# An attention and feed-forward block on one core: all heads take their four query tiles from the fourth to the first

## The chip, the cores and the metric

The kernel runs on one core of a Trainium2 chip. The metric is the device time of one execution in microseconds (us), lower is better.

## What is computed

Eight sequences of 512 tokens and 512 features go through an adaptive layernorm, a causal attention with 16 heads and low-rank queries and keys, a second layernorm and a feed-forward with eight gated low-rank experts. All is float32.

```python
h = _layernorm(x, axis=-1) * (1 + ca) + sa
# attention on h
kv_c = x @ W_kvd + b_kvd
q_c = x @ W_qd + b_qd
q = jnp.concatenate([queries_c, queries_r], axis=-1)
k = jnp.concatenate([keys_c, keys_r], axis=-1)
scores = jnp.einsum('bhqd,bhkd->bhqk', q, k) * scale
causal = jnp.triu(jnp.ones((s, s), dtype=bool), k=1)
scores = jnp.where(causal[None, None], jnp.float32(-1000000000.0), scores)
probs = jax.nn.softmax(scores, axis=-1)
ctx = jnp.einsum('bhqk,bhkd->bhqd', probs, values)
return ctx @ W_o + b_o
# then
x = x + ga * attention
h = _layernorm(x, axis=-1) * (1 + cb) + sb
x = x + gb * ffn(h)   # base product, top-2 of 8 experts of rank 16
```

## The kernel before

The batch entries are taken one after the other. The 512 queries of a head are four tiles of 128 rows (i or t = 0 to 3). Since the mask is causal, tile i has scores against (i + 1) x 128 keys only, so the tiles cost 1, 2, 3 and 4 blocks. Every product is done in three float32r passes (`three`, lines 312 to 314): each operand is split into a high and a low part, and high x high, high x low and low x high are added in PSUM.

For each head and tile the work goes through four engines:

- `score(j, i)` on TensorE (PE): three passes against the latent keys and two against the rotary part (lines 312 to 314, 406, 407), into bank `sk[i]`. It waits for the low part of the head's query (`qa`) and, at the first tile, for the transfers of `pack`.
- VectorE (DVE) takes the row minimum with the mask added (L1266) and forms the bias `nb` (L1269). ScalarE (ACT) takes the exp with row sums (L936). DVE takes the reciprocal (L1277), and GpSimd (POOL) multiplies the row by it (`normalise`, L1781).
- `turn(j, i)`: PE transposes the i + 1 blocks of the row (L418), ACT copies the high part out (L943), DVE subtracts for the low part (L1283) and with that frees the bank.
- `context(n, j)`: PE multiplies the turned rows with the latent values, over all four tiles, and waits for the low part of the last turn.

`query`, `spin` (rotary products), `feature` (transposes of the normed input), `latent` and `project` are further PE steps. All of them, and `turn` and `context`, take the next of four PSUM banks `mb0` to `mb3` in rotation; `m_bank` waits until DVE has freed it. A query goes from PE to ACT (L898, high part) and DVE (L1206, low part). A feature goes to ACT twice (L905, L908) and then to DVE (L1204). L931 on ACT and L1776 on POOL or L1239 on DVE split the rotated queries and keys of the next group.

The order of the work is written out by hand, engine by engine, in the functions `group` and `batch` of each engine. Each engine works in its own order and waits on semaphores. A group n is four heads, h0 = 4n to h0 + 3, and a batch has four groups: a first one, two middle ones and a last one, with different fillers. A group is written as four sections. Section j turns head j, scores head j + 1 (section 3 scores head 0 of the next group), runs a later query and fillers, and ends in `context(n, j)`. The query that section 1 runs, `query(h0 + 3)`, is needed by `score(3, ...)` in section 2; `query(h0 + 4)` of section 2 by `score(0, ...)` in section 3; `query(h0 + 5)` by the next group.

After the last group come the projections, the second layernorm, the experts, the base product (`base`, into the banks `sk`) and the output.

SyncE issues the transfers: the weights, and `pack`, which brings the rotated parts of one head in place (L792, L793) when they are split and the head two before is scored.

## Time and profile before

| | |
|---|---|
| runs (us) | 2096.25, 2100.14, 2100.39; median 2100.14 |
| profiled execution | 2098.68 us, of which the profile's span is 2096.8 us |
| PE busy | 2015.1 us (96%), 10860 matmuls |
| PE weight loads busy | 1685.4 us (80%) |
| DVE, ACT, POOL busy | 1409.5, 849.0, 806.5 us (67%, 40%, 38%) |
| mean granted TensorE clock | 0.989 |
| chain that ended last | PE 82%, DVE 10%, ACT 4%, DMA 2% |

The profile names an instruction by its line, engine, operation and tiles (written <- read). A matmul is listed from its start to the modelled end of its results, so two that follow each other overlap. In brackets behind a row of the timeline stands the idle time of its engine ahead of it and what ended it.

### The profile page before, as it was taken

How to read it: one execution, taken by the hardware profiler on the slowest of the kernel's cores; microseconds unless marked ns; L12 is line 12 of the kernel's file. 1: busy time of each engine (PE TensorE's matmuls, PEld its weight loads, DVE VectorE, ACT ScalarE, POOL GpSimd, SP SyncE). 2: the span in 40 equal slices, each digit the busy share in tenths (PEclk: the TensorE clock that was granted, in tenths of full speed). 3: DMA queues.
4: the chain of work that ended last, by engine and by line, in shares of the span. 5: the costliest groups of instructions: out<-in, count | busy, mean ns of one | idle time of the engine just before them, and what ended most of it. 6: DMA issues, size and time to landing. Idle time of an engine off the chain costs nothing.

```text
span 2096.8 us, 31380 instructions
## 1 busy us (share of the span) xinstructions
PE 2015.1 (96%) x10860; PEld 1685.4 (80%) x10860; DVE 1409.5 (67%) x4077; ACT 849.0 (40%) x2155; POOL 806.5 (38%) x889
## 2 busy tenths in 40 slices
PE   5889999999999999999999999999999999999987
PEld 1448888888878888888878888788887888788876
DVE  4457667676776666776676767776667767766654
ACT  2325433354434444254433444244442544334431
POOL 2124434444244442444244442444434542444422
PEclk9999999999999999999999999999999999999998
DMA  8977553565554653575635654546635655456541
GB/s 323 370 260 190 160 150 130 162 154 155 164 176 118 185 150 126 153 179 146 171 124 150 161 155 153 177 131 172 162 130 149 166 154 165 136 150 156 153 142 58
DMA packets 111668, 344.06 MB, mean 164 GB/s; under 512 B 13954, under 2 KB 14114, under 8 KB 109464
## 3 DMA queue, kind: packets, MB, share of 16 engines
q1 hardware_dynamic: 108360, 330.95, 54.7%
q0 software_dynamic: 3152, 11.10, 1.4%
q8 instruction: 89, 1.46, 0.3%
q14 instruction: 67, 0.55, 0.1%
HBM read 211.90 MB, written 29.43 MB: 115 GB/s over the span
## 4 chain that ended last, share of the span: by engine, by line
PE 82%; DVE 10%; ACT 4%; DMA 2%; issue 1%; POOL 0%; SPq 0%; POOLq 0%; DVEq 0%
PE mb L312 17%; PE mb L314 16%; PE mb L313 16%; PE mb L418 6%; PE sk L312 5%; PE sk L314 5%; PE sk L313 5%; PE sk L407 3%; PE sk L406 3%; DVE pT L1283 1%; DMA acc<-in_wmod 1%; PE mb L484 1%; ACT pr L936 1%; DVE sk L1266 1%; ACT mb L905 1%; DVE acc L1333 1%
## 5 line engine op out<-in xcount | busy, mean ns | idle before, releaser
L1781 POOL TENSOR_TENSOR pr<-pr,rsm 128x128 f32<-128x128 f32 (+3 forms) x512 | 368.6, 720 | 872.2 <-DVE rsm L1277 865.7
L936 ACT ACTIVATE pr<-sk,nb 128x128 f32<-128x128 f32 (+3 forms) x512 | 270.2, 528 | 419.2 <-DVE nb L1269 418.6
L1283 DVE TENSOR_TENSOR pT<-mb,pT 128x128 fp32r<-128x128 f32 (+3 forms) x512 | 236.1, 483 | 52.3 <-ACT pT L943 48.6
L1266 DVE CUSTOM_DVE_ANT_0 sk<-sk,cst 128x128 f32<-128x128 f32 (+3 forms) x512 | 248.6, 486 | 2.9 <-PE sk L407 2.9
L943 ACT ACTIVATE pT<-mb 128x128 fp32r<-128x128 f32 (+3 forms) x512 | 203.3, 437 | 96.6 <-PE mb L418 87.9
L418 PE MATMUL mb<-cst,pr 128*128 128x128 f32 x1280 | 202.6, 276 | 8.4 <-POOL pr L1781 6.6
L312 PE MATMUL sk<-kvT,qa 128*128 128x128 f32 (+3 forms) x512 | 190.3, 372 | 9.9 <-DVE hT L1204 6.4
L1206 DVE SCALAR_TENSOR_TENSOR qa<-mb,qbias,qa 128x512 fp32r<-128x512 f32 x128 | 95.0, 746 | 129.9 <-ACT qa L898 129.9
L418 PEld LDWEIGHTS mb<-cst,pr 128*128 128x128 f32 x1280 | 149.0, 141 | 28.0 <-DVE pT L1283 7.3
L312 PE MATMUL mb<-pT,kvr 128*128 128x512 f32 (+3 forms) x512 | 160.8, 314 | 10.1 <-DVE pT L1283 10.1
L314 PE MATMUL mb<-pT,kvr 128*128 128x512 f32 (+3 forms) x512 | 165.8, 324 | 0.0
L314 PE MATMUL sk<-kvT,qa 128*128 128x128 f32 (+3 forms) x512 | 165.7, 324 | 0.0
L313 PE MATMUL mb<-pT,kvr 128*128 128x512 f32 (+3 forms) x512 | 165.5, 323 | 0.0
L407 PE MATMUL sk<-kk,q 128*128 128x128 f32 (+3 forms) x512 | 165.4, 323 | 0.0
L313 PE MATMUL sk<-kvT,qa 128*128 128x128 f32 (+3 forms) x512 | 165.0, 322 | 0.0
L406 PE MATMUL sk<-kk,q 128*128 128x128 f32 (+3 forms) x512 | 164.6, 322 | 0.0
L898 ACT ACTIVATE qa<-mb,qbias 128x512 fp32r<-128x512 f32 x128 | 87.8, 686 | 166.2 <-PE mb L314 165.8
L312 PE MATMUL mb<-qcT,wp 128*128 128x512 f32 x384 | 154.7, 403 | 0.0
L1269 DVE TENSOR_SCALAR nb<-nmx,cb 128x1 f32<-128x1 f32 x512 | 139.9, 273 | 18.5
L314 PE MATMUL mb<-qcT,wp 128*128 128x512 f32 x384 | 152.2, 396 | 0.0
L313 PE MATMUL mb<-qcT,wp 128*128 128x512 f32 x384 | 152.0, 396 | 0.0
L1776 POOL TENSOR_TENSOR rr<-rr 128x512 fp32r<-128x512 f32 x108 | 140.7, 1323 | 28.7 <-ACT rr L931 28.7
(215 smaller groups left out, 4900.6 us busy)
## 6 DMA issues: line engine op xcount, KB each, us to landing
kk<-rr SPq DMA_DIRECT2D x256, 256.0 KB, 4.7
wvo<-wvo_d SPq DMA_DIRECT2D x32, 2048.0 KB, 8.1
wp<-wp_d SPq DMA_DIRECT2D x129, 384.0 KB, 4.5
q<-rr SPq DMA_DIRECT2D x256, 128.0 KB, 3.9
wr<-wr_d SPq DMA_DIRECT2D x33, 768.0 KB, 5.8
xn<-in_x SPq DMA_DIRECT2D x16, 1024.0 KB, 9.2
pT<-base_d SPq DMA_DIRECT2D x8, 2048.0 KB, 7.8
rr<-in_heads_w SPq DMA_DIRECT2D x16, 576.5 KB, 7.1
```

Source lines behind the costliest of these rows:

```text
L312: nc.tensor.matmul(o, a[HI], b[HI], start=first, stop=False, skip_group_check=True)
L313: nc.tensor.matmul(o, a[HI], b[LO], start=False, stop=False, skip_group_check=True)
L314: return nc.tensor.matmul(o, a[LO], b[HI], start=False, stop=last, skip_group_check=True)
L406: nc.tensor.matmul(ps, q2[:, j % 2, q], kk[:, j % 2, HI, 0:w], start=False, stop=False, skip_group_check=True)
L407: nc.tensor.matmul(ps, q2[:, j % 2, q], kk[:, j % 2, LO, 0:w], start=False, stop=True, skip_group_check=True).then_inc(s_full, 1)
L418: mm = nc.tensor.transpose(ps[:, k * P:(k + 1) * P], pr[:, j % 2, o + k * P:o + (k + 1) * P], idf)
L936: nc.scalar.activation(pr[:, j % 2, o:o + w], sk[i][:, 0:w], ACT.Exp, bias=nb[:, j % 2, i:i + 1], scale=-1.0, accum_out=sm[:, j % 2, i:i + ...
L943: nc.scalar.activation(pTv[:, HI, 0:i + 1, i * P:(i + 1) * P], mb[pl.slot("m")][:, 0:w].rearrange("p (k n) -> p k n", n=P), ACT.Copy).then ...
L1266: nc.vector.tensor_tensor_reduce(ps, ps, maskt[:, S - w:S], -SCALE, 3.0e38, ALU.add, ALU.min, nmx[:, j % 2, i:i + 1]).then_inc(s_min, 1)
L1283: nc.vector.tensor_tensor(pTv[:, LO, at[0], at[1]], mb[pl.slot("m")][:, 0:w].rearrange("p (k n) -> p k n", n=P), pTv[:, HI, at[0], at[1]], ...
L1776: nc.gpsimd.tensor_tensor(dst[LO], tmp[:, kind, half, :], dst[HI], ALU.subtract).then_inc(rot_lo, 1)
L1781: nc.gpsimd.tensor_tensor(pr[:, j % 2, o:o + w], pr[:, j % 2, o:o + w], rsm[:, j % 2, i:i + 1].broadcast_to([P, w]), ALU.mult).then_inc(p_ ...
```

## The change

Tiles are taken in the order 3, 2, 1, 0 wherever they were taken 0, 1, 2, 3: scores, softmax, turns, the base product, the second layernorm's output and the stores. The order of the other steps around them is written anew on all engines. In the middle and last groups the turns stand in two pairs, (3, 2) and (1, 0), where they were (0, 1), 2 and 3. The waits ask for the same counts in the new order; ahead of the experts' last product PE now waits for both halves of `midT` at once. The diff of PE's part, shortened:

```diff
+TILES = tuple(reversed(range(NT)))
...
-                if i == 0:
+                if i == TILES[0]:
...
-                    pe.wait_ge(y_mul, pl.at("y", i + 1))
+                    pe.wait_ge(y_mul, pl.at("y", TILES.index(i) + 1))
...
 
-                turn(0, 0)
-                turn(0, 1)
+                turn(0, 3)
+                turn(0, 2)
                 if first:
-                    turn(0, 2)
-                    turn(0, 3)
+                    turn(0, 1)
+                    turn(0, 0)
                     query(h0 + 2)
-                    for i in range(NT):
+                    for i in TILES:
                         score(1, i, after_y=True)
                     spin(n + 1, QQ, 1)
                 elif not last:
+                    score(1, 3)
+                    spin(n + 1, KK, 0)
+                    score(1, 2)
+                    turn(0, 1)
+                    turn(0, 0)
+                    spin(n + 1, KK, 1)
+                    score(1, 1)
                     score(1, 0)
-                    score(1, 1)
-                    spin(n + 1, KK, 0)
-                    turn(0, 2)
-                    score(1, 2)
-                    spin(n + 1, KK, 1)
-                    turn(0, 3)
-                    score(1, 3)
                     query(h0 + 2)
...
 
-                turn(1, 0)
-                turn(1, 1)
-                score(2, 0)
+                turn(1, 3)
+                turn(1, 2)
+                score(2, 3)
                 if last and more:
                     pe.wait_ge(ln_xn, pl.at("xn"))
                     feature(0)
-                score(2, 1)
-                if not first and not last:
-                    spin(n + 1, QQ, 1)
-                elif last and more:
-                    feature(1)
                 elif last:
                     project(0)
-                turn(1, 2)
+                elif not first:
+                    spin(n + 1, QQ, 1)
                 score(2, 2)
                 if last and more:
+                    feature(1)
+                turn(1, 1)
+                turn(1, 0)
+                score(2, 1)
+                if last and more:
                     feature(2)
-                turn(1, 3)
-                score(2, 3)
+                score(2, 0)
                 if not first and not last:
                     project(0)
                 query(h0 + 3)
...
                 feature(3)
                 if more:
+                    score(0, 2)
                     score(0, 1)
-                    score(0, 2)
-                    score(0, 3)
+                    score(0, 0)
                 pe.wait_ge(ff_in, pl.at("batch") * 16 + 16)
                 for t in range(NT):
                     ps = m_bank()
...
-                    pe.wait_ge(s_exp, pl.at("s", t + 1))
+                    pe.wait_ge(s_exp, pl.at("s", TILES.index(t) + 1))
...
-                base(0)
-                base(1)
+                base(3)
+                base(2)
...
-                    if t % 2 == 0:
-                        pe.wait_ge(m_free, pl.at("m", t // 2 - 1))
+                base(0)
+                pe.wait_ge(m_free, pl.at("m"))
+                for t in TILES:
...
-                for t in range(NT):
-                    sp.wait_ge(y_done, NT * b + t + 1)
+                for k, t in enumerate(TILES):
```

Of ACT's part, section 1:

```diff
+                turn(3)
+                turn(2)
                 if first:
+                    score(2, 3)
+                    turn(1)
                     turn(0)
+                    spun(n + 1, KK)
+                    score(2, 2)
+                    score(2, 1)
+                    spun(n + 1, QQ)
+                    score(2, 0)
+                    query(h0 + 3)
...
+                elif more:
+                    feature(0, 0)
+                    score(2, 3)
+                    feature(1, 0)
+                    turn(1)
+                    turn(0)
+                    score(2, 2)
+                    feature(2, 0)
                     score(2, 1)
-                    turn(3)
-                    spun(n + 1, KK)
+                    score(2, 0)
                     query(h0 + 3)
+                    feature(3, 0)
...
-                    spun(n + 1, QQ)
-                    score(2, 3)
```

The built programs show the new order at the three places that matter most. Line numbers of PE's part are higher by one after the change. First PE at the start of a batch, section 0 of the first group: four turns and the first matmul of `query(h0 + 2)`, which fill the banks `mb1`, `mb2`, `mb3`, `mb0` and again `mb1`. Before:

```order
L418 MATMUL mb1<-cst,pr 128x128
L418 MATMUL mb2<-cst,pr 128x128 x2
L418 MATMUL mb3<-cst,pr 128x128 x3
L418 MATMUL mb0<-cst,pr 128x128 x4
L312 MATMUL mb1<-qcT,wp 128x512
```

After:

```order
L419 MATMUL mb1<-cst,pr 128x128 x4
L419 MATMUL mb2<-cst,pr 128x128 x3
L419 MATMUL mb3<-cst,pr 128x128 x2
L419 MATMUL mb0<-cst,pr 128x128
L313 MATMUL mb1<-qcT,wp 128x512
```

The bank that the query takes over holds the turned tile of one block before, and that of four blocks after.

Then ACT in section 1 of the first group (pT is a turn, sk a tile's exp, rr the split of rotated parts, qa the query). Before:

```order
L943 ACTIVATE pT<-mb0 128x128
L943 ACTIVATE pT<-mb1 128x2x128
L936 ACTIVATE pr,sm<-sk0,nb 128x128
L943 ACTIVATE pT<-mb2 128x3x128
L936 ACTIVATE pr,sm<-sk1,nb 128x256
L943 ACTIVATE pT<-mb3 128x4x128
L931 ACTIVATE rr<-rr 128x512 x2
L898 ACTIVATE qa<-mb0,qbias 128x512
L936 ACTIVATE pr,sm<-sk2,nb 128x384
L931 ACTIVATE rr<-rr 128x512 x2
L936 ACTIVATE pr,sm<-sk3,nb 128x512
```

After:

```order
L943 ACTIVATE pT<-mb0 128x4x128
L943 ACTIVATE pT<-mb1 128x3x128
L936 ACTIVATE pr,sm<-sk3,nb 128x512
L943 ACTIVATE pT<-mb2 128x2x128
L943 ACTIVATE pT<-mb3 128x128
L931 ACTIVATE rr<-rr 128x512 x2
L936 ACTIVATE pr,sm<-sk2,nb 128x384
L936 ACTIVATE pr,sm<-sk1,nb 128x256
L931 ACTIVATE rr<-rr 128x512 x2
L936 ACTIVATE pr,sm<-sk0,nb 128x128
L898 ACTIVATE qa<-mb0,qbias 128x512
```

The query moves from ahead of the exps of the third and fourth tile to behind all four exps and both pairs of L931.

Last, ACT in section 1 of the last group, from the first feature to the query. Before:

```order
L905 ACTIVATE mb2<-mb2,modb 128x512
L908 ACTIVATE hT<-mb2 128x512
L936 ACTIVATE pr,sm<-sk0,nb 128x128
L905 ACTIVATE mb3<-mb3,modb 128x512
L908 ACTIVATE hT<-mb3 128x512
L936 ACTIVATE pr,sm<-sk1,nb 128x256
L943 ACTIVATE pT<-mb0 128x3x128
L905 ACTIVATE mb1<-mb1,modb 128x512
L908 ACTIVATE hT<-mb1 128x512
L943 ACTIVATE pT<-mb2 128x4x128
L936 ACTIVATE pr,sm<-sk2,nb 128x384
L898 ACTIVATE qa<-mb3,qbias 128x512
```

After:

```order
L905 ACTIVATE mb2<-mb2,modb 128x512
L908 ACTIVATE hT<-mb2 128x512
L936 ACTIVATE pr,sm<-sk3,nb 128x512
L905 ACTIVATE mb3<-mb3,modb 128x512
L908 ACTIVATE hT<-mb3 128x512
L943 ACTIVATE pT<-mb0 128x2x128
L943 ACTIVATE pT<-mb1 128x128
L936 ACTIVATE pr,sm<-sk2,nb 128x384
L905 ACTIVATE mb2<-mb2,modb 128x512
L908 ACTIVATE hT<-mb2 128x512
L936 ACTIVATE pr,sm<-sk1,nb 128x256
L936 ACTIVATE pr,sm<-sk0,nb 128x128
```

The query follows as the next row (L898, again from `mb3`). In both orders it takes `mb3` over from the second feature; ahead of that feature ACT now has the exp of the fourth tile, and before it had that of the first.

## Rows read from the trace of the kernel before

**Rows 1.** Part 1 of the page: busy time, share of the span, instructions.

```profile
PE 2015.1 (96%) x10860; PEld 1685.4 (80%) x10860; DVE 1409.5 (67%) x4077; ACT 849.0 (40%) x2155; POOL 806.5 (38%) x889
```

**Rows 2.** PE's waits, 160 to 2000 us: in total, times, longest.

```profile
PE mb L312 <- DVE pT L1283: 7.9, 15, 0.6
```

**Rows 3.** Timeline, start of a batch: start, duration, engine, line, tiles [idle before <- releaser].

```profile
643.05 1.25 PE L418 MATMUL mb<-cst,pr 128*128 128x128 f32 x10
...
644.29 0.47 PE L312 MATMUL mb<-qcT,wp 128*128 128x512 f32 x1
...
645.07 0.40 PE L312 MATMUL mb<-qcT,wp 128*128 128x512 f32 x1
645.30 0.40 PE L313 MATMUL mb<-qcT,wp 128*128 128x512 f32 x1
```

**Rows 4.** Groups by line and form: busy us, mean ns | idle before.

```profile
L936 ACT ACTIVATE pr<-sk,nb 128x512 f32<-128x512 f32 x128 | 88.1, 688 | 125.4 <-DVE nb L1269 125.4
L943 ACT ACTIVATE pT<-mb 128x512 fp32r<-128x512 f32 x128 | 76.2, 596 | 9.8 <-PE mb L418 8.7
L931 ACT ACTIVATE rr<-rr 128x512 fp32r<-128x512 f32 x128 | 73.8, 631 | 50.5 <-POOL rr L1770 49.2 <-DMA kk<-rr 0.9 <-PE sk L509 0.3
L936 ACT ACTIVATE pr<-sk,nb 128x128 f32<-128x128 f32 x128 | 47.0, 367 | 146.1 <-DVE nb L1269 145.6
...
L1269 DVE TENSOR_SCALAR nb<-nmx,cb 128x1 f32<-128x1 f32 x512 | 139.9, 273 | 18.5
L1283 DVE TENSOR_TENSOR pT<-mb,pT 128x512 fp32r<-128x512 f32 x128 | 87.4, 683 | 11.5 <-ACT pT L943 11.5
L1266 DVE CUSTOM_DVE_ANT_0 sk<-sk,cst 128x512 f32<-128x512 f32 x128 | 87.4, 683 | 1.1 <-PE sk L407 1.1
```

**Rows 5.** Timeline, first group of a batch, from `context(n, 0)` on.

```profile
651.75 0.40 PE L312 MATMUL mb<-pT,kvr 128*128 128x512 f32 x1
...
660.24 0.69 ACT L898 ACTIVATE qa<-mb,qbias 128x512 fp32r<-128x512 f32 x1 [1.15 <-PE mb L314]
...
660.97 0.75 DVE L1206 SCALAR_TENSOR_TENSOR qa<-mb,qbias,qa 128x512 fp32r<-128x512 f32 x1 [1.34 <-ACT qa L898]
...
662.18 0.31 PE L312 MATMUL sk<-kvT,qa 128*128 128x128 f32 x1
...
662.67 1.28 DVE L1239 TENSOR_TENSOR rr<-rr 128x512 fp32r<-128x512 f32 x2
...
665.29 0.63 PE L418 MATMUL mb<-cst,pr 128*128 128x128 f32 x4 [0.51 <-POOL pr L1781]
...
669.80 0.47 PE L312 MATMUL mb<-pT,kvr 128*128 128x512 f32 x1 [0.63 <-DVE pT L1283]
```

**Rows 6.** Timeline, last group of a batch: second feature, the query, a turn.

```profile
802.11 0.75 ACT L905 ACTIVATE mb<-mb,modb 128x512 f32<-128x512 f32 x1
...
803.52 0.69 DVE L1204 TENSOR_TENSOR hT<-mb,hT 128x512 fp32r<-128x512 f32 x1 [0.15 <-ACT hT L908]
...
804.56 0.39 PE L312 MATMUL mb<-qcT,wp 128*128 128x512 f32 x1
...
810.90 0.55 PE L418 MATMUL mb<-cst,pr 128*128 128x128 f32 x3 [0.16 <-DVE hT L1204]
```

**Rows 7.** Stretches: length, busy us (x) of PE, PEld, DVE, ACT, POOL; PEclk, DMA, GB/s.

```profile
144.40:147.80 3.40, 1.47 (x10) 1.06 (x9) 2.18 (x4) 0.00 (x0) 2.46 (x2) 1.00 0.90 186
148.20:151.50 3.30, 3.30 (x12) 2.92 (x11) 1.99 (x10) 1.69 (x6) 1.01 (x2) 0.53 0.92 256
...
853.00:858.00 5.00, 4.01 (x23) 2.54 (x22) 4.22 (x11) 2.77 (x5) 0.90 (x2) 1.00 1.02 238
```

**Rows 8.** PE's waits, 0 to 158 us (first row) and 2000 to 2060 us.

```profile
PE mb L418 <- POOL pr L1781: 2.5, 2, 1.9
...
PE mb L312 <- DVE pT L1283: 2.2, 2, 1.5
...
PE sk L312 <- DVE qa L1206: 0.9, 1, 0.9
```

More of the change, by code:

```diff
@@ L1006, in _ @@
             pl.done("spin", "spin", "spin")
-            for i in range(NT):
+            for i in TILES:
                 score(0, i)
@@ L1627, in group @@
-                    if last and more:
-                        feature(3)
-                    elif last:
-                        project(1, n % NG == 1)
-                context(n, 1)
+                    project(1, fresh)
+                context(n, 1)
+                turn(3)
+                turn(2)
+                score(3, 3)
+                score(3, 2)
+                reciprocal(3, 3)
+                if last and not more:
+                    project(2, fresh)
+                turn(1)
```

435 lines of the change are left out of this document (209 added, 226 removed).

## The prediction

> **What bounds the kernel now.** I read the head of the page first: TensorE (PE) is busy for 2015.1 of 2096.8 us [rows 1]. A busy share can hide bubbles, so I went on to the starts in its timeline. Matmuls of 512 columns last 0.40 us but start 0.23 us apart [rows 3], so each overlaps the next, and a stall costs its idle time plus about 0.16 us. The ten transposes of 128 columns took 1.25 us, some 0.11 us apart and the last 0.27 us long [rows 3]. Then the waits of PE: outside the opening and the last batch, the largest entry is 15 waits of `context` for the low part of a turned tile, 7.9 us in all [rows 2]. So the PE queue is the path, its content does not change, and only its waits can move the time. What matters is where in PE's order something arrives late, now and after.
>
> In the timeline of one batch (the other full ones look the same) the two middle groups have no idle time on PE worth the name. The waits stand in section 2 of the first group (section j turns head j and scores the next): `turn(2, 3)` waits 0.51 us for POOL's normalise, and `context(n, 2)` 0.63 us for the turned fourth tile [rows 5]; with the overlap, 0.67 and 0.79 us. In section 2 of the last group `turn(2, 2)` waits 0.16 us for a bank [rows 6], about 0.3 us with the overlap, and other small waits make some 0.2 us more there.
>
> **What the change does, step by step.** No matmul is added or removed; spans of 512, 384, 256 and 128 columns only change places. The groups of transposes fall from three to two in most heads, which I cost at nothing: a matmul after transposes starts early and lasts longer, and the sum of the two spacings stays the same. The price lies in what ACT and DVE do, in order, between PE's steps.
>
> 1. *First group, section 0: a bank.* The ring has four banks of `mb`. Four turns fill them, and the `query` behind them takes the bank of the first turn. That was the tile of one block; now it is the tile of four. The turn ends 0.6 us after it starts (three spacings and one length of a transpose), then 0.60 us on ACT and 0.68 us on DVE [rows 4], with 0.04 us at each handover: 2.0 us. The query started 1.24 us after the first transpose [rows 3]. **+0.8 us** per batch, eight times.
>
> 2. *First group, section 1 into 2: the query behind four exps.* Before, ACT took `query(h0 + 3)` ahead of the scores of tiles 3 and 4; its low part started on DVE at 660.97, ended at 661.72, and PE's scores started at 662.18 [rows 5]: 0.46 us to spare. Now the query is ACT's last piece of section 1, behind all four exps and all four L931 copies, as the order above shows. I count from the end of `context(n, 0)` on PE. ACT's and DVE's parts of the context and of two turns keep DVE busy until 2.4 us. Min, its read-out and the bias of the widest tile (0.68 and 0.27 at the two ends, 1.0 in all) end at 3.4; its exp of 0.69 and the read-out of its sums at 4.3; two small turns 4.65; two L931 copies, 0.52 us apart, 5.7; the exp of 384 columns 6.35. DVE then does a reciprocal and the 256-column min, 7.25; exp 7.8; two L931 copies 8.85; exp of 128 columns (0.37 and read-out) 9.3; query 0.69 and its low part 0.75, 10.7 [rows 4, 5]. PE gets to `score(3, 3)` at 8.8: before, it came from the start of `context(n, 0)` to the scores of section 2 in 10.4 us without a wait (651.75 to 662.18 [rows 5]); of this the first context is 1.9 and its last result 0.16, and seven transposes now stand where three stood, 0.4. **+1.9 us** per batch.
>
> 3. *First group, section 2 into 3: the same again.* From the end of that low part: reciprocal and two DVE subtractions L1239 [rows 5] 1.3, context and two turns 1.7, min and bias 1.0, exp 0.9, two turns 0.4, exp 0.65, reciprocal and min 0.9, exp 0.6, min 0.65, exp 0.45, query and low part 1.35: 9.9 us. PE needs one section's work between the two scores: the 10.4 us less one context and three transposes, 8.3 us. **+1.55 us**. No project stands in this section to cover it.
>
> 4. *The old stalls there go*: the fourth tile's exp is now the first of the section, so its normalise is done long before its turn, and the turn ahead of `context` is one block, with a score and a query behind it. **-1.46 us**. Steps 1 to 4: +2.8 us, in eight batches **+22.4 us**.
>
> 5. *Middle groups*: nothing. Spins and projects add 2.1 us of PE work per section or more, and in the same count the low part of each query ends 0.9 us or more ahead of its scores. The gap bounds this from below (no gain is possible where PE never waits); one late query per group of the size of step 2, less that cover, bounds it from above.
>
> 6. *Last group, section 1: the bank of feature 1.* `query(h0 + 3)` takes the bank of `feature(1)`, which PE now transposes 1.3 us later (behind a score of 512 and one of 384 columns, not of 128 and 256), while ACT has the 512-column exp ahead of it, 0.88 us. A feature leaves its bank in 2.1 us (ACT starts at 802.11, DVE's 0.69 us from 803.52 [rows 6]). The query had 0.35 us to spare (804.21 to 804.56 [rows 6]); now it waits about 1.0 us, feature 2 another 0.1. Against that go the 0.5 us of section 2, and 0.1 us ahead of the last context. **+0.55 us**, in seven batches **+3.9 us**.
>
> 7. *Once each.* In the opening `turn(0, 2)` waited 1.9 us and `turn(0, 3)` 0.6 us for POOL, 2.5 us in all [rows 8]; the widest tile now starts its softmax first and finishes under the others: -2.2 us. In the last batch a context waits 0.7 and 1.5 us for the turned fourth tile and a score 0.9 us for a query [rows 8]. The first and third of these go, with their overlap 0.9 + 1.05 us; the second keeps most of its length, since four turns still follow each other there: -0.55 us. **-4.7 us**.
>
> 8. *The clock.* After PE had stood idle for about 1.9 us in a 3.4 us stretch its granted clock read 0.53 in the next 3.3 us [rows 7], the lower of its two levels, 1.2 GHz; 0.47 of 3.3 us are lost each time, 1.6 us. At the batch boundary (about 1.0 us idle in 5 us) it stayed at 1.00 [rows 7]. The new wait of 1.9 us is nearest to the first row, but work surrounds it. Bounds: no batch, and all eight (12.8 us). I take three: **+4.8 us**.
>
> Base work, feed-forward and stores in falling order cost nothing: each wait asks for the same count of exps or evictions, in the new order. The four transfers of a `pack` are asked for 2.6 us later in the first group (its last L1239 ends later), but what they feed is needed later too.
>
> Sum: 22.4 + 3.9 - 4.7 + 4.8 = +26.4 us on the profiled execution's 2098.7 us: **2125 us**. That execution lies 1.5 us below the median of the runs, 2100.1, within their own spread of 4 us.
>
> **Rivals.**
> - *Faster*: only the stalls go. If ACT and DVE reach the moved queries in time, then 8 x 1.46, 7 x 0.6 and 4.7 us are won: 2078 us. This decides if the count in step 2 is 1.9 us too long, that is if the second and first exp don't wait for DVE. For it: the widest tile's chain starts first everywhere. Against it: 0.46 us to spare today [rows 5], and four exps and two copies, over 3 us, put ahead. Chance 0.12. A rule speaks on this side too. The Trainium skill (Trainium Kernel Development and Optimization, Performance Expectations) holds matmul busy time a bad metric for the distance to the roofline and wants the busy share of weight loads; at 80% [rows 1] that would leave TensorE a fifth of the span, 411 us, for a better order to win from. The first half agrees with the overlapping starts in rows 3; the second does not fit the stretches in which 512-column matmuls follow at 0.23 us without a gap, with a weight load under each.
> - *Nothing*: the two late queries cost 0.4 us each, not 1.9 and 1.55: 8 x (0.8 + 0.8 - 1.46) + 3.9 - 4.7, 2099 us. Chance 0.08.
> - *The clock falls in every batch*: 12.8 for 4.8 us, 2133 us. Chance 0.15.
> - *Middle groups lose too*: seven transposes and a 512-column score at each section's start push DVE back, and one query per group comes 1.2 us late: 16 x 1.2, 2144 us. Decides if my slack of 0.9 us is wrong by 2 us. Chance 0.10.
> - The forecast as summed, 2110 to 2132 for +-0.5 us in each of steps 2 and 3 and the clock at zero: 0.55.
>
> **How the numbers follow.** Within 0.2%, about what a measurement of this kernel can tell from no change, is 2096 to 2104 us. Slower: 0.55 + 0.15 + 0.10 = 0.80; same 0.08; faster 0.12. The range runs from 2104, where the two waits come at half their size and the clock never falls, to the dearest rival's 2144; what it leaves out is the 0.20 of the first two rivals.
>
> **What would show it.** In the first group of each batch PE should idle about 0.8 us ahead of `query(h0 + 2)` for DVE's L1279 (L1283 before), and 1.5 to 2 us ahead of `score(3, 3)` in section 2 and `score(0, 3)` in section 3 for the query's low part (`qa`, DVE); the waits of `context` for `pT` should nearly vanish from PE's waits, and POOL's with them. The middle groups should last as long as before. Low clock around these waits would settle step 8. If PE's idle time there is under 0.5 us each, steps 2 and 3 are wrong; if middle groups are longer, step 5 is.

## The result, and the profile after

The changed kernel takes 2120.39 us (median of four runs, 2119.14 to 2121.36) against 2100.26 us for the kernel before in the same series: ratio 1.0099, 95% interval 1.0083 to 1.0115. It is about 1% slower. Its profiled execution took 2120.12 us, with a span of 2118.3 us and a mean granted clock of 0.989, as before: 21.4 us more than the profiled 2098.68 us before.

The head of the page, to be read beside [rows 1], shows the same matmuls and, within a point, the same busy share of every engine:

```profile
PE 2017.2 (95%) x10860; PEld 1688.1 (80%) x10860; DVE 1417.6 (67%) x4077; ACT 843.4 (40%) x2155; POOL 802.8 (38%) x889
```

PE's waits between 160 and 2000 us (total, times, longest), the list that [rows 2] came from, name what is new. In the changed kernel the lines of PE count one higher, those of DVE four lower and those of POOL five higher than before (L418 is L419, L1283 is L1279, L1239 is L1235; POOL's normalise L1781 is L1786, and its L1776 is L1781).

```profile
PE sk L313 <- DVE qa L1202: 21.4, 15, 2.5
PE mb L313 <- DVE pT L1279: 8.4, 14, 0.9
PE sk L313 <- DVE hT L1200: 7.9, 7, 1.4
PE mb L313 <- DVE hT L1200: 6.1, 7, 0.9
```

The first row is the scores that wait for a query's low part: 15 times, 21.4 us (that the run is longer by the same figure is chance). The second had 7.9 us before, but stands for something else now: mostly a `query` that waits for the bank of a turned tile. The third is not new: the next batch's first scores, among the features behind the last group, waited 6.4 us in six places before. The fourth is the query behind the features of the last group. The timeline of PE in the first group shows the three waits one by one (the row that ends each idle time, with the one ahead of it):

```profile
647.87 1.25 PE L419 MATMUL mb<-cst,pr 128*128 128x128 f32 x10
649.97 0.47 PE L313 MATMUL mb<-qcT,wp 128*128 128x512 f32 x1 [0.85 <-DVE pT L1279]
...
657.43 0.39 PE L313 MATMUL mb<-pT,kvr 128*128 128x512 f32 x1
...
667.55 0.95 PE L419 MATMUL mb<-cst,pr 128*128 128x128 f32 x7
670.00 0.53 PE L313 MATMUL sk<-kvT,qa 128*128 128x512 f32 x1 [1.50 <-DVE qa L1202]
...
675.93 0.47 PE L313 MATMUL mb<-pT,kvr 128*128 128x512 f32 x1
...
677.87 0.96 PE L419 MATMUL mb<-cst,pr 128*128 128x128 f32 x7
680.02 0.50 PE L313 MATMUL sk<-kvT,qa 128*128 128x512 f32 x1 [1.19 <-DVE qa L1202]
```

The `query` of section 0 waits 0.85 us idle, `score(3, 3)` 1.50 us and `score(0, 3)` 1.19 us. `context(n, 2)` at 675.93 has no wait worth a bracket, where it had 0.63 us [rows 5]. Each stall costs its idle time and some 0.16 us of lost overlap: 1.01, 1.66 and 1.35 us.

Why `score(3, 3)` waits stands in the timelines of ACT and DVE in the same section:

```profile
663.98 1.16 ACT L931 ACTIVATE rr<-rr 128x512 fp32r<-128x512 f32 x2
665.02 0.59 ACT L936 ACTIVATE pr<-sk,nb 128x384 f32<-128x384 f32 x1
...
666.63 0.48 ACT L936 ACTIVATE pr<-sk,nb 128x256 f32<-128x256 f32 x1 [0.93 <-DVE nb L1265]
...
667.09 1.14 ACT L931 ACTIVATE rr<-rr 128x512 fp32r<-128x512 f32 x2
668.13 0.35 ACT L936 ACTIVATE pr<-sk,nb 128x128 f32<-128x128 f32 x1
...
668.48 0.68 ACT L898 ACTIVATE qa<-mb,qbias 128x512 fp32r<-128x512 f32 x1
...
669.19 0.75 DVE L1202 SCALAR_TENSOR_TENSOR qa<-mb,qbias,qa 128x512 fp32r<-128x512 f32 x1 [1.80 <-ACT qa L898]
```

PE's last matmul of the query ends at about 665.9 (the context's first starts right behind it). ACT reaches the query only at 668.48, since the exps of 256 and 128 columns, for the first of which it waits 0.93 us for DVE, and two more L931 copies stand in between. The low part ends at 669.94, and PE goes on at 670.00.

The last group shows the query behind feature 1's bank, 0.87 us idle:

```profile
813.17 0.47 PE L313 MATMUL mb<-qcT,wp 128*128 128x512 f32 x1 [0.87 <-DVE hT L1200]
```

In the first batch two waits stand close together, where the later batches have the one of 1.50 us:

```profile
173.40 0.52 PE L419 MATMUL mb<-cst,pr 128*128 128x128 f32 x3 [1.02 <-POOL pr L1786]
...
176.45 0.79 PE L313 MATMUL sk<-kvT,qa 128*128 128x512 f32 x1 [2.53 <-DVE qa L1202]
```

These stretches show the clock (columns as in [rows 7], PE's busy time alone), the first four in the changed kernel and the last in the kernel before:

```profile
145.80:149.10 3.30, 3.30 (x13) 0.50 0.90 249
171.50:176.00 4.50, 1.40 (x12) 1.00 0.21 74
176.30:179.70 3.40, 3.25 (x8) 0.53 0.14 25
665.00:670.00 5.00, 3.50 (x24) 1.00 0.28 80
```

```profile
155.30:158.60 3.30, 3.30 (x10) 0.50 0.99 384
```

Of the new waits only that of the first batch, with 3.1 us idle in its 4.5 us, was followed by half clock (0.53). Around the same wait in a later batch it read 1.00. Between 140 us and the first context the kernel before had two such stretches (148.20 [rows 7] and 155.30), and the changed kernel has one (145.80).

To add all this up I took the starts of the contexts on PE as marks. Each full batch starts at the same place, for instance:

```profile
657.43 0.39 PE L313 MATMUL mb<-pT,kvr 128*128 128x512 f32 x1
...
904.19 0.39 PE L313 MATMUL mb<-pT,kvr 128*128 128x512 f32 x1
```

That is 246.76 us. Before, the first mark stood at 651.75 [rows 5] and the second here, 243.27 us later:

```profile
895.02 0.40 PE L312 MATMUL mb<-pT,kvr 128*128 128x512 f32 x1
```

The mean over the second to the seventh batch, in us:

| stretch | before | after | difference |
|---|---|---|---|
| first group, `context` 0 to 1 | 8.29 | 8.27 | -0.02 |
| first group, 1 to 2 (holds `score(3, 3)` of section 2) | 9.76 | 10.24 | +0.48 |
| first group, 2 to 3 (holds `score(0, 3)` of section 3) | 8.36 | 9.77 | +1.41 |
| from there to the last group's `context` 0 | 118.94 | 118.82 | -0.12 |
| last group, 0 to 3 | 33.01 | 33.51 | +0.50 |
| from there to the next batch's `context` 0 | 65.13 | 66.09 | +0.96 |
| batch | 243.48 | 246.70 | +3.22 |

Six batches make 19.3 of the 21.4 us. The rest is the first batch and the ends, and these are told below.

### The profile page after: what moved, and what is told of

Read it like the earlier page. It is cut to its first block, busy times and chain, and to the rows that moved or that the text cites. A ratio compares the mean times of both kernels' runs of the same rounds, so it can differ in the third digit from the quotient of the medians.

```text
span 2118.3 us, 31380 instructions
## 1 busy us (share of the span) xinstructions
PE 2017.2 (95%) x10860; PEld 1688.1 (80%) x10860; DVE 1417.6 (67%) x4077; ACT 843.4 (40%) x2155; POOL 802.8 (38%) x889
## 3 DMA queue, kind: packets, MB, share of 16 engines
q8 instruction: 89, 1.46, 0.3%
## 4 chain that ended last, share of the span: by engine, by line
PE 80%; DVE 10%; ACT 6%; DMA 3%; issue 2%; POOL 0%; SPq 0%; POOLq 0%; DVEq 0%; ACTq 0%
PE mb L313 16%; PE mb L315 16%; PE mb L314 16%; PE mb L419 5%; PE sk L314 5%; PE sk L313 5%; PE sk L315 5%; PE sk L408 3%; PE sk L407 3%; ACT pr L936 2%; PE mb L485 1%; DMA acc<-in_wmod 1%; DVE pT L1279 1%; DVE acc L1329 1%; DVE hT L1200 1%
## 5 line engine op out<-in xcount | busy, mean ns | idle before, releaser
L1786 POOL TENSOR_TENSOR pr<-pr,rsm 128x512 f32<-128x512 f32 (+3 forms) x512 | 367.5, 726 | 897.9 <-DVE rsm L1273 897.9
L936 ACT ACTIVATE pr<-sk,nb 128x512 f32<-128x512 f32 (+3 forms) x512 | 270.9, 529 | 400.4 <-DVE nb L1265 396.9
L1262 DVE CUSTOM_DVE_ANT_0 sk<-sk,cst 128x512 f32<-128x512 f32 (+3 forms) x512 | 248.7, 486 | 10.1 <-PE sk L408 10.0
L943 ACT ACTIVATE pT<-mb 128x512 fp32r<-128x512 f32 (+3 forms) x512 | 195.4, 439 | 130.9 <-PE mb L419 123.6
L1279 DVE TENSOR_TENSOR pT<-mb,pT 128x512 fp32r<-128x512 f32 (+3 forms) x512 | 225.4, 482 | 13.6 <-ACT pT L943 8.3
L313 PE MATMUL sk<-kvT,qa 128*128 128x512 f32 (+3 forms) x512 | 177.7, 347 | 32.8 <-DVE qa L1202 21.8
L419 PE MATMUL mb<-cst,pr 128*128 128x128 f32 x1280 | 184.8, 275 | 2.4 <-POOL pr L1786 1.9
L314 PE MATMUL sk<-kvT,qa 128*128 128x512 f32 (+3 forms) x512 | 165.9, 324 | 0.0
L315 PE MATMUL sk<-kvT,qa 128*128 128x512 f32 (+3 forms) x512 | 165.5, 323 | 0.0
L408 PE MATMUL sk<-kk,q 128*128 128x512 f32 (+3 forms) x512 | 165.4, 323 | 0.0
L407 PE MATMUL sk<-kk,q 128*128 128x512 f32 (+3 forms) x512 | 165.2, 323 | 0.0
L419 PEld LDWEIGHTS mb<-cst,pr 128*128 128x128 f32 x1280 | 145.4, 140 | 11.7 <-issue 2.9
L898 ACT ACTIVATE qa<-mb,qbias 128x512 fp32r<-128x512 f32 x128 | 87.8, 686 | 161.4 <-PE mb L315 161.0
L1781 POOL TENSOR_TENSOR rr<-rr 128x512 fp32r<-128x512 f32 x108 | 140.2, 1319 | 19.5 <-ACT rr L931 19.5
```

Source lines behind the costliest of these rows:

```text
L313: nc.tensor.matmul(o, a[HI], b[HI], start=first, stop=False, skip_group_check=True)
L314: nc.tensor.matmul(o, a[HI], b[LO], start=False, stop=False, skip_group_check=True)
L315: return nc.tensor.matmul(o, a[LO], b[HI], start=False, stop=last, skip_group_check=True)
L407: nc.tensor.matmul(ps, q2[:, j % 2, q], kk[:, j % 2, HI, 0:w], start=False, stop=False, skip_group_check=True)
L408: nc.tensor.matmul(ps, q2[:, j % 2, q], kk[:, j % 2, LO, 0:w], start=False, stop=True, skip_group_check=True).then_inc(s_full, 1)
L419: mm = nc.tensor.transpose(ps[:, k * P:(k + 1) * P], pr[:, j % 2, o + k * P:o + (k + 1) * P], idf)
```

## The experiments

The theory going in: the order of the tiles costs nothing by itself; the places that the queries and features got in the order of ACT and DVE cost it all. The rivals: DVE has a backlog there in whatever order; or it is the clock. "Batch", "1 to 2" and "2 to 3" are means over the second to the seventh batch, as above, in the one profiled execution of each kernel.

| kernel | median us | ratio to before, 95% interval | batch | 1 to 2 | 2 to 3 |
|---|---|---|---|---|---|
| before | | | 243.5 | 9.76 | 8.36 |
| after | 2120.4 | 1.0099 (1.0083 to 1.0115) | 246.7 | 10.24 | 9.77 |
| e_before_late | 2120.2 | 1.0108 (1.0084 to 1.0132) | 245.9 | 11.36 | 9.47 |
| a_early1 | 2117.4 | 1.0074 (1.0048 to 1.0100) | 246.7 | 10.06 | 9.76 |
| b_early2 | 2111.1 | 1.0050 (1.0036 to 1.0064) | 245.2 | 10.23 | 8.29 |
| c_bank | 2114.0 | 1.0048 (1.0032 to 1.0064) | 245.6 | 10.24 | 9.76 |
| d_feature | 2123.6 | 1.0103 (1.0078 to 1.0129) | 247.2 | 10.24 | 9.78 |
| d2_early | 2119.2 | 1.0103 (1.0082 to 1.0124) | 246.5 | 10.24 | 9.76 |
| h_spin | 2123.1 | 1.0125 (1.0104 to 1.0147) | 246.6 | 8.92 | 10.95 |
| hbc | 2119.1 | 1.0101 (1.0079 to 1.0123) | 246.4 | 8.92 | 12.08 |
| k_ctx | 2114.9 | 1.0085 (1.0071 to 1.0100) | 246.0 | 9.46 | 9.76 |
| kabc | 2098.0 | 1.0000 (0.9991 to 1.0010) | 243.6 | 8.52 | 9.40 |
| kabcd2 | 2095.3 | 0.9994 (0.9983 to 1.0006) | 243.3 | 8.52 | 9.41 |
| n_all | 2093.2 | 0.9975 (0.9965 to 0.9985) | 243.0 | 8.58 | 8.90 |

The kernel before ran beside each series (medians of 2096.9 to 2100.9 us), and the ratios go by its runs in the same series. Kernels of different series are best compared by their ratios.

### The late query in rising order

```diff
                     spun(n + 1, KK)
-                    query(h0 + 3)
                     score(2, 2)
                     spun(n + 1, QQ)
                     score(2, 3)
+                    query(h0 + 3)
...
-                if first:
-                    query(h0 + 4)
                 score(3, 3)
+                if first:
+                    query(h0 + 4)
```

This is the kernel before, on ACT. On DVE only `query(h0 + 3)` moves, behind the last minimum, and the reciprocal of the fourth tile goes ahead of the two L1239 subtractions; `query(h0 + 4)` stood behind all four minima there already.

> The kernel before (rising order) with one edit: in the first group's sections 1 and 2, ACT and DVE take the queries h0 + 3 and h0 + 4 behind all four exps instead of ahead of the last one or two. Theory (it is the query's place that costs, not the falling order of the tiles): score(3, 0) and score(0, 0) wait for the low part of the query, in sum +2 to +3.5 us per batch over 243.5 us, minus what the earlier exp of the fourth tile gives back of the 0.51 and 0.63 us waits there; 2113 to 2125 us. Rival (in rising order the last exp and the query fit in any order, and only the widest tile at the head of the section makes the chain long): batch within 0.5 us of 243.5, time within 5 us of 2100 us.

With the tiles rising as before, the two late queries (and the one reciprocal moved with them) made the batch 2.4 us longer, and the time 2120 us. The scores of section 2 then wait for the query as they do in the changed kernel, and in section 3 a turn waits for the bank that the late query leaves:

```profile
667.36 0.52 PE L418 MATMUL mb<-cst,pr 128*128 128x128 f32 x3
669.17 0.33 PE L312 MATMUL sk<-kvT,qa 128*128 128x128 f32 x1 [1.30 <-DVE qa L1206]
...
676.85 0.47 PE L312 MATMUL mb<-pT,kvr 128*128 128x512 f32 x1 [1.06 <-DVE pT L1283]
...
680.21 0.55 PE L418 MATMUL mb<-cst,pr 128*128 128x128 f32 x3 [0.90 <-DVE qa L1206]
```

So a late query costs nearly as much with rising tiles: with the overlap 1.46 and 1.06 us, against 1.66 and 1.35. That this kernel takes as long as the changed one is chance: the changed one also pays for the bank of section 0 and in the last group, and no longer has the old stalls. The old wait of `context(n, 2)` stays there and grows from 0.63 us [rows 5] to 1.06. It has another cause and, as the changed kernel shows, falling order removes it.

### The early query of section 2, and the bank of section 0

These and all edits below start from the changed kernel; ACT is shown, DVE goes the same way.

```diff
                 score(3, 2)
+                if first:
+                    query(h0 + 4)
                 score(3, 1)
                 score(3, 0)
```

> The changed kernel with one edit: in the first group's section 2, ACT and DVE take query(h0 + 4) right behind the second exp instead of behind all four. Theory: the wait of score(0, 3) in section 3, 1.35 us idle, goes in eight batches, -8 x 1.5 = -12 us (some 2108 us); the wait of section 1 stays at 1.65 us. Rival (DVE is the bound): under 4 us gained, a wait of about 1 us appears behind the next turns. A third way: the wait of section 2 is only the echo of that of section 1 (DVE falls behind there and never catches up); then this edit gains little and the edit of section 1 alone would take both away, -26 us.

The wait of `score(0, 3)` is gone, the stretch 2 to 3 falls from 9.77 to 8.29 us, below that of the kernel before, and nothing takes its place: the batch is 1.5 us shorter. DVE is not the bound there, and the wait is no echo of section 1's, which stays at 1.48 us. The time, 2111.1 us, is 3 above the 2108 expected.

```diff
                     turn(0, 1)
-                    turn(0, 0)
                     query(h0 + 2)
+                    turn(0, 0)
```

> The changed kernel with one edit: in the first group's section 0, query(h0 + 2) comes ahead of turn(0, 0) on PE, ACT and DVE, so it takes the fourth bank of the ring and turn(0, 0) takes that of turn(0, 3), 2.3 us of query later. Theory (the bank of the four-block tile makes the wait): the 1.0 us idle ahead of the query goes in eight batches, -8 x 0.9 to 1.0 = -7 to -8 us (some 2113 us). Rival (it is the work of ACT and DVE on the widest tiles that PE meets, in whatever bank): the wait turns up ahead of turn(0, 0) or the next scores, change within 2 us.

The stretch that holds it fell from 66.09 to 64.97 us, the batch by 1.1 us. The query took a bank that was free and started right behind the nine transposes of the turns of tiles 3, 2 and 1, with no idle time:

```profile
650.71 1.15 PE L419 MATMUL mb<-cst,pr 128*128 128x128 f32 x9
651.61 0.48 PE L313 MATMUL mb<-qcT,wp 128*128 128x512 f32 x1
```

No wait took its place ahead of `turn(0, 0)` or the next scores, as the rival wanted: it was the bank.

### The early query of section 1: three things behind each other

```diff
                     score(2, 2)
+                    query(h0 + 3)
                     score(2, 1)
                     spun(n + 1, QQ)
                     score(2, 0)
-                    query(h0 + 3)
```

> The changed kernel with one edit: in the first group's section 1, ACT and DVE take query(h0 + 3) right behind the second exp and ahead of the last two exps, instead of behind all four. Theory (the place of the query on ACT and DVE makes the wait): the wait of score(3, 3) for the query's low part, 1.65 us idle in the changed kernel, goes in all eight batches, so about -8 x 1.8 = -14 us (some 2106 us); a part of it, up to 0.5 us per batch, may come back as a wait of turn(2, 1) for POOL's normalise. Rival (DVE is the bound of that stretch, whatever the order): the two last minima move back and a wait of similar length stands ahead of turn(2, 1) or the next scores, within 4 us of the changed kernel's 2120 us. Rival on the 20 us as a whole (they are clock, not waits): no change in the idle time ahead of the scores and the granted clock decides.

My theory missed here. The time, 2117.4 us, lies within the rival's 4 us of the changed kernel. The scores no longer waited, but the stretch 1 to 2 lost only 0.18 us, since a wait of almost the same length came up right behind, ahead of the last transpose, that of `turn(2, 0)`. The timelines of PE, DVE, and POOL:

```profile
667.56 0.38 PE L419 MATMUL mb<-cst,pr 128*128 128x128 f32 x2
669.07 0.33 PE L419 MATMUL mb<-cst,pr 128*128 128x128 f32 x1 [1.13 <-DVE hT L1200]
```

```profile
666.52 1.90 DVE L1235 TENSOR_TENSOR rr<-rr 128x512 fp32r<-128x512 f32 x2 [0.56 <-POOL rr L1781]
668.34 0.68 DVE L1200 TENSOR_TENSOR hT<-mb,hT 128x512 fp32r<-128x512 f32 x1
```

```profile
663.95 2.54 POOL L1781 TENSOR_TENSOR rr<-rr 128x512 fp32r<-128x512 f32 x2
666.44 1.42 POOL L1786 TENSOR_TENSOR pr<-pr,rsm 128x256 f32<-128x256 f32 x2
```

The transpose takes over the bank of `context(n, 1)`. DVE frees it at 669.02, since its two L1235 subtractions stand ahead of the context's low part, and these have waited for POOL's two L1781. In the changed kernel this second wait is hidden behind the first.

The next edit keeps the early query and puts the subtractions behind the next section's first minimum, on DVE:

```diff
-                    dve.wait_ge(rot_lo, told["unit", KK, n + 1])
-                    spin_lo(n + 1, QQ, 0)
-                    spin_lo(n + 1, QQ, 1)
...
                 score(3, 3)
+                if first:
+                    dve.wait_ge(rot_lo, told["unit", KK, n + 1])
+                    spin_lo(n + 1, QQ, 0)
+                    spin_lo(n + 1, QQ, 1)
                 score(3, 2)
```

> The kernel with the early query of section 1 (2117 us; its batch of 246.5 us is 0.2 us shorter than the changed kernel's 246.7), with one more edit: DVE's two subtractions for the QQ spin (spin_lo, 1.98 us) come behind the first minimum of the next section instead of ahead of the low part of context(n, 1). Theory now (two things held PE there, one behind the other: the query behind four exps, and the low part of context(n, 1) behind the two subtractions, whose bank turn(2, 0) takes over): the wait of 1.29 us ahead of turn(2, 0) goes, and each full batch becomes 1.2 to 1.8 us shorter, some 2105 us. A part may stay as a wait of turn(2, 1) for POOL, whose two L1781 of 1.3 us stand ahead of its normalise. Rival (DVE as a whole is full from section 1 to section 3): the 2 us only move on, to score(0, 3) or to context(n, 2), and the batch stays within 0.4 us of 246.5.

The stretch 1 to 2 fell to 8.92 us, as the theory wanted, and the next rose to 10.95, as the rival wanted. But it was not DVE. With all three repairs of the first group together (this one, the early query of section 2, the query ahead of `turn(0, 0)`) the same wait stood there:

> Falling order with the early query and the moved subtractions in section 1, the early query in section 2, and the query ahead of turn(0, 0) in section 0: all three repairs of the first group. If the three waits are separate, the batch becomes 246.7 - 1.2 to 1.8 - 1.5 - 1.1 = 242.3 to 242.9 us, below the kernel before's 243.5 us, and the time some 2090 to 2095 us. Rival (they are one backlog of DVE that moves on): the gains don't add, batch above 243.5 us, time above 2100 us.

The batch stayed at 246.4 us and the time at 2119.1, where the theory wanted 2090 to 2095; in number the rival was right again. Its reason, one backlog of DVE, was not. Timelines of DVE, SyncE's queue and PE in that kernel (its lines of DVE are those of before):

```profile
672.79 1.28 DVE L1239 TENSOR_TENSOR rr<-rr 128x512 fp32r<-128x512 f32 x2
...
676.44 0.74 DVE L1206 SCALAR_TENSOR_TENSOR qa<-mb,qbias,qa 128x512 fp32r<-128x512 f32 x1
```

```profile
674.11 0.54 SPq L792 DMA_DIRECT2D q<-rr  x1
674.69 0.60 SPq L793 DMA_DIRECT2D kk<-rr  x1
675.33 0.60 SPq L792 DMA_DIRECT2D q<-rr  x1
675.98 1.10 SPq L793 DMA_DIRECT2D kk<-rr  x1
```

```profile
680.73 0.47 PE L313 MATMUL sk<-kvT,qa 128*128 128x512 f32 x1 [2.18 <-DVE pT L1283]
```

The query's low part is done at 677.18, 3.5 us before the scores start, and the releaser that the profile names is a turned tile's low part, which these scores don't read. What they do wait for besides is the `pack`. Its four transfers are asked for from the end of the subtractions on (674.07), the last at 675.98, and a transfer of that kind takes 4.7 us from issue to landing (the list of DMA issues around the last one):

```profile
kk<-rr SPq DMA_DIRECT2D x1, 256.0 KB, 4.7
```

This is 680.7. The pack lands 6.6 us behind the subtractions, so these can't be put off. Behind this wait of 2.18 us the clock fell too, as the stretches ahead of its end and behind it show:

```profile
675.00:680.40 5.40, 3.05 (x20) 1.00 0.85 175
680.50:683.90 3.40, 3.17 (x10) 0.59 0.93 187
```

It fell so in some batches of this kernel and not in others, and its batches are 244.5 to 248.5 us long.

The middle way keeps the early query and puts the subtractions right behind the low part of `context(n, 1)`:

```diff
                 context(n, 1)
+                if first:
+                    dve.wait_ge(rot_lo, told["unit", KK, n + 1])
+                    spin_lo(n + 1, QQ, 0)
+                    spin_lo(n + 1, QQ, 1)
```

> The kernel with the early query of section 1 (2117 us, batch 246.5 us), with DVE's two QQ subtractions right behind the low part of context(n, 1) instead of right ahead of it (a delay of 0.7 us for them, not of 3 us as in the kernel that put them behind the next minimum). There the transfers of the pack landed 2 us later, and score(0, 3) waited 2.4 us for them. Theory (two bounds: the bank of the context's low part, and the pack, which lands 6.5 us behind the subtractions): the wait of 1.29 us ahead of turn(2, 0) goes, the pack lands before score(0, 3) needs it, and the batch becomes 246.7 - 1.2 to 1.8 = 244.9 to 245.5 us, some 2108 to 2110 us. Rival (DVE's backlog, whatever the order): the 1.98 us then delay turn(2, 3) and turn(2, 2) on DVE and with them query(h0 + 4), which waits for the bank of turn(2, 3), and context(n, 2): batch within 0.4 us of 246.5.

The batch came to 246.0 us, a gain of 0.7 over the changed kernel, between theory and rival. The idle time ahead of `turn(2, 0)` was gone but for 0.2 us, but `context(n, 2)` waited 0.78 us for a turned tile that DVE reached late.

### Features of the last group

```diff
+                if last and more:
+                    feature(1)
                 score(2, 2)
-                if last and more:
-                    feature(1)
```

This is PE's part, against the changed kernel. ACT and DVE take the feature ahead of the exp and the reciprocal of the widest tile.

> The changed kernel with one edit: in the last group's section 1, feature(1) comes right behind feature(0) on PE (ahead of score(2, 2)), and ACT and DVE take it ahead of the exp and the reciprocal of the widest tile. Theory (query(h0 + 3) waits for the bank that feature(1) leaves late): the 1.04 us idle ahead of that query goes in the seven batches that have features, -7 x 1.1 = -8 us (some 2112 us). Rival (ACT has as much to do before that query anyway): the wait moves to feature(2) or turn(2, 3), and the time stays within 2 us of 2120 us.

The wait ahead of the query fell from 0.87 to 0.20 us idle, and the query's low part came late for `turn(2, 2)`, which takes its bank:

```profile
816.58 0.47 PE L313 MATMUL mb<-qcT,wp 128*128 128x512 f32 x1 [0.20 <-DVE hT L1200]
...
822.65 0.55 PE L419 MATMUL mb<-cst,pr 128*128 128x128 f32 x3 [0.97 <-DVE qa L1202]
```

The batch became 0.5 us longer, which neither the theory nor its rival had. With the query ahead of the last two exps as well (ACT; DVE likewise):

```diff
                     feature(2, 0)
+                    query(h0 + 3)
                     score(2, 1)
                     score(2, 0)
-                    query(h0 + 3)
```

> The kernel with feature(1) moved forward (2123.6 us; batch 247.2 us: the wait for feature 1's bank fell from 1.04 to 0.36 us, but turn(2, 2) waited 1.13 us for the bank that the query's low part leaves, since ACT took the query behind the last two exps), with one more edit: ACT and DVE take query(h0 + 3) ahead of the last two exps of the last group's section 1. Theory (that query's place on ACT is the second wait): turn(2, 2) no longer waits, the batch becomes 246.7 - 0.7 = 246.0 us, some 2115 us. Rival (ACT is full between the features, and something else is late next, such as turn(2, 1) behind the third exp): batch 246.7 us or more, no gain over the changed kernel's 2120 us.

The second wait fell to 0.2 us, and the batch to 246.5 us, 0.2 under the changed kernel. The time, 2119.2 us, can't be told from its 2120.4. Most of what one step gains there another loses.

### All repairs together

The repairs of sections 0, 1 (query early, subtractions behind the context) and 2, and in section 2 the two small turns taken earlier on ACT and DVE:

```diff
                 turn(3)
                 turn(2)
+                if first:
+                    turn(1)
+                    turn(0)
                 score(3, 3)
```

> Falling order with all repairs of the first group: the query ahead of turn(0, 0) in section 0; the early query and the subtractions behind the context in section 1; in section 2 the early query, and turn(2, 1) and turn(2, 0) ahead of the second exp and minimum on ACT and DVE. If the waits are three separate ones, batch 246.7 - 1.1 - 1.5 - 1.5 = 242.6 us (242.2 to 243.2), and the time some 2088 to 2096 us, below the kernel before. Rival (one wait is only traded for another, the pack or DVE): batch above 243.5 us.

> The same repairs of the first group, and in the last group feature(1) right behind feature(0) and the query ahead of the last two exps, which by itself made the batch 0.3 us shorter. Expected 0.3 us per batch, 2 us, below the kernel with the first group's repairs alone; between 2086 and 2094 us, ratio to the kernel before 0.993 to 0.998. Rival: nothing of it is left, since the last group's section 1 follows the first group's by 170 us of middle groups without a wait, so both are independent and the 0.3 us should stay; if they don't, the 0.3 us were spread of the batches.

The first reached 2098.0 us, the time of before, though I had expected 2088 to 2096: its batch is 243.6 us, just past the 243.5 from which the rival (one wait traded for another) counted. The second, with the last group's edits, reached 2095.3 us, not told apart from before either and outside the expected 2086 to 2094; its batch is 0.2 us shorter. In the first group one wait is left there, ahead of `score(0, 3)`:

```profile
669.74 0.47 PE L313 MATMUL sk<-kvT,qa 128*128 128x512 f32 x1 [0.60 <-issue]
```

```profile
661.58 1.51 DVE L1243 TENSOR_TENSOR rr<-rr 128x512 fp32r<-128x512 f32 x2
```

I took it for the pack again: the subtractions (L1243 in this kernel) ended at 663.09, and 6.65 us later the scores start. The last kernel tests that, by getting the subtractions done sooner:

```diff
+                if first:
+                    spin_lo(n + 1, KK, 0)
                 normalise(2, 2)
-                if not last:
+                if not first and not last:
                     spin_lo(n + 1, KK, 0)
+                if not last:
                     spin_lo(n + 1, KK, 1)
```

This is POOL, against the second of the two. On DVE the subtractions stand ahead of the context again.

> The kernel with all repairs (2095.3 us, batch 243.3 us) still has score(0, 3) waiting 0.8 us in each full batch: the pack lands 6.6 us behind the end of DVE's two QQ subtractions, and they stand behind the low part of context(n, 1). Here they stand ahead of it again, as in the changed kernel, but POOL takes the first of its two L1781 ahead of normalise(2, 2), so that both end some 0.9 us sooner and DVE can start. Theory (that wait is for the pack): the pack lands about 1 us sooner in the section, the 0.8 us go, turn(2, 0) waits some 0.1 to 0.4 us longer for the bank of context(n, 1): batch 242.5 to 242.9 us, 2088 to 2092 us, ratio to before 0.995 to 0.998. Rival (the wait of score(0, 3) is not the pack's, or the bank of context(n, 1) is as late as in the kernel with the early query alone, 1.3 us): batch 243.3 us or more.

The wait of `score(0, 3)` is gone, and the stretch 2 to 3 falls from 9.41 to 8.90 us. The next one is 0.46 us idle for the bank of `context(n, 2)`:

```profile
673.83 0.33 PE L419 MATMUL mb<-cst,pr 128*128 128x128 f32 x1 [0.46 <-DVE hT L1208]
```

The batch, 243.0 us, is a little over the 242.5 to 242.9 expected. At 2093.2 us, ratio 0.9975 (0.9965 to 0.9985), this kernel beats the one before, by 0.25%, and by its ratio the changed one: falling order with the other steps where it needs them is worth a little. Whether the same care would win as much in rising order no run shows. Most of what the edits won only paid back the 3.2 us per batch.

## Why the prediction was right, and where a step of it missed

The forecast of 2125 us against 2120.4 measured, in the range and on the right side, came out of terms that the trace can be held against one by one. The waits that it named are there and make the time longer; the clock is the term that missed.

1. *The bank of section 0*, +0.8 us: 0.85 us idle, +0.96 us in the stretch. Shown by the kernel that takes another bank: 1.1 us back.
2. *The query behind four exps in section 1*, +1.9 us: the count said 10.7 us from the end of `context(n, 0)` to the low part, and it ended 10.5 us behind (659.4 to 669.94); the wait cost 1.66 us. That the query's place makes it is shown by the kernel in rising order. What the step did not see: behind this wait stood a second, the bank of `context(n, 1)`, of nearly the same price. The sum is not touched by it, but the remedy that the step suggests does not work.
3. *The same in section 2*, +1.55 us: 1.35 us, and +1.41 in the stretch; the edit gave 1.5 back. Shown.
4. *The old stalls go*, -1.46 us: of the stretch 1 to 2, +0.48 us is what is left of 1.66 and this, so they gave 1.2 us. `context(n, 2)` keeps 0.16 us.
5. *Middle groups*, nothing: -0.12 us over all of them.
6. *The last group*, +0.55 us: +0.50 us. The query's wait is 0.87 us idle, with its overlap the 1.0 us counted.
7. *Once each*, -4.7 us. From its first context to the end the last batch took 227.36 us, against 227.90; its first group loses 1.7 us there as in the other batches, so it gave 2.2 of the 2.5 us. In part the size is luck: of the waits that were to go, the context's of 0.7 us went, but the score's of 0.89 us fell to 0.41 only, and 0.6 us come from behind the last context.

   In the opening the waits for POOL fell from 2.5 us to 0.75 and 0.16, 1.6 us for the 2.2 counted. The first context started 4.5 us sooner (160.21 against 164.68), with one stretch of half clock less (1.6 us) and 2.0 us gained before the first scores (144.93 against 146.95), where the diff changes nothing and PE waited 7.1 us instead of 10.2 for the transfers of `in_wmod`. So these 2.0 us are not to be put down to the change: kernels with the same falling opening started their first context anywhere from 158.6 to 164.1 us, and one with the rising opening at 161.96.

   In the first batch `score(3, 3)` waited 2.53 us and a turn 1.02 us, and the clock fell behind them. By the first context of the second batch the changed kernel was 2.7 us late (410.77 against 408.03), where the terms of steps 1 to 7 ask for 2.0 (3.35 for the batch, 0.8 for the bank wait counted ahead of the first context, 2.2 less for the opening). That is near, but it is a sum of parts that single profiles do not settle, and the bank wait counted there did not come.
8. *The clock*, +4.8 us for three of eight batches, missed. Behind the new waits it fell in one batch, the first, where half the clock for 3.4 us costs 1.6 us; the 1.5 us idle of each later batch left it at 1.00. Against that one fall stands the one that the opening lost. The mean granted clock is 0.989 in both kernels, so over the whole run the clock added nothing. The row that I took as nearest, 1.9 us idle in 3.4, was not near enough. Length alone does not decide: the wait of 2.18 us in the kernel with three repairs did bring the clock down, to 0.59, in some of its batches and not in others, and one of 2.63 us in the kernel with the early query of section 1 (it ended at 864.98) left it at 1.00.

So the sum was right to 5 us on the profiled executions (26.4 against 21.4), and nearly all of the miss is the 4.8 us of step 8. Steps 1 to 6 said +3.35 us per batch, and the trace says +3.22. Two bounds in the forecast do not follow from its own terms: 0.5 us more or less in each of steps 2 and 3, with the clock at zero, gives 2112 to 2128 us and not 2110 to 2132, and the two waits at half their size without the clock give 2106 and not 2104. Neither changes what was forecast. Of the rivals, those on the faster side fell as the text had it: the moved queries did not reach DVE in time. The clock in every batch and losing middle groups did not happen.

The rule of the Trainium skill that was weighed there (Trainium Kernel Development and Optimization, Performance Expectations), by which weight loads at 80% would leave TensorE a fifth of the span to win, finds no support in these runs: the best of these kernels, at 2093 us, gets under the kernel before by 0.25% with the same matmuls, while the waits that are left on PE in its first group are under 0.5 us each.

## What to carry to other kernels

Where PE hardly stops, the order of the tiles itself costs little (here a bank wait of 1.0 us per batch, against old stalls of 1.2 us that it took away). What costs is the place of each short step that PE waits for in the queues of the engines behind it. Give the piece that PE needs next its place ahead of exps that are needed later, and let a wide tile's bank be taken over by a step that comes late. When you take a wait away, look for the one that it hides: behind section 1 here three lay one behind the other (a query's low part, a bank that DVE frees late, a transfer's landing); the edit at the first gained 0.2 us of 1.7, and the one at the second moved its gain to the third.

## What the runs showed of the hardware

VectorE's two subtractions of rotated parts took 1.28 us where POOL had nothing to do (the kernel with three repairs, L1239 at 672.79) and 1.90 us beside POOL's L1786 (the kernel with the early query, L1235 at 666.52). POOL's two products of 256 and 128 columns took 0.97 us together in the kernel with three repairs (670.30) and 1.42 us in that stretch. The Trainium skill (SBUF — State Buffer, SBUF: two separate sides) says that a VectorE operation with two SBUF inputs and a GpSimd operation that reads SBUF exclude each other through a shared pair of ports for the whole instruction. The traces agree in that both get slower: from 666.44 to 668.42 the four instructions took 1.98 us, against 2.25 us for the two lone times added, which is near to taking turns. Who held what for how long they do not show.

A set of four transfers from SBUF to SBUF (128 and 256 KB each) takes long: 6.6 us from the subtraction that releases them to the scores that read them, of which 1.9 us is SyncE asking for them one after the other and 4.7 us the last one's landing. And the profile can name a wrong releaser for such a wait: "DVE pT" in one kernel, "issue" in another. That the engine named had long been done is the sign.
